# A decoder on eight cores: cross-attention terms stored once and placed in long rows, and some first loads on ACT's queue

## The chip, the cores and the metric

The kernel runs on the 8 cores of one Trainium2 chip. The batch of 64 sequences is split, 8 to a core; the cores share no data. A core has five engines that run side by side, each through a list of its own: TensorE (PE, with its weight loads as PEld), VectorE (DVE), ScalarE (ACT), GpSimd (POOL) and SyncE (SP, which here only issues DMAs); 16 DMA engines move what is issued. The metric is the device time in microseconds (us) of the slowest core.

## The reference, cut to what matters

Two decoder layers on x (64 x 128 x 128), with a context of 120 keys for each sequence:

```python
x = x + ssm_gate(layernorm(x))                    # FFT convolution, gelu gates
x = x + cross_attention(layernorm(x), ctx, mask)  # 16 heads of 8, softmax
x = x + low_rank_ffn(layernorm(x))                # gelu
x = x + self_attention(layernorm(x))              # distance bias, softmax
x = x + linear_attention(layernorm(x), ctx)       # elu + 1, layernorm inside
x = x + fp4_swiglu(layernorm(x))                  # blocks of 16, quantised
```

The change is in the cross-attention of the first layer:

```python
Q, K, V = heads(q @ wq.T + bq), heads(k @ wk.T + bk), heads(v @ wv.T + bv)
scores = einsum("bhqd,bhkd->bhqk", Q, K) / sqrt(8)
weights = softmax(where(mask == 0, -1e9, scores))
```

## The kernel before, in words

A core works on its 8 sequences in G = 4 groups of two (GB = 2, W = 256 columns); the keys are made in two halves of H2 = 512 columns, that is of two groups each. Stages are written as small functions for one engine each, and a table `ORDER` lists for every engine the order in which the stages of all groups stand (`keys.1` is stage keys, half 1; `peaks.213` is group 2, sequence 1, unit 3; the digit behind @ is a bank of PSUM). The table is written out by hand, one string for each engine, so a stage that waits holds up all that stands behind it on its engine. SP's list is the order of its DMA issues.

The scores are formed in bf16 out of split numbers: a query and a key are each cut into a high, a middle and a low term (`query_high` on ACT, L1274; a subtraction on POOL, `query_left`, L1472; `query_mid` on ACT, L1278; `query_low` on POOL, L1476; the keys likewise at L1264, L1464, L1268, L1468). Six products of terms are kept, so 6 x 16 = 96 rows (PR) stand side by side in `q6` and `k6`, with the 8 pairs of heads along the row. To get there the terms go through DRAM: `store_keys` (L1536) and `store_queries` (L1557) write each term as often as it is needed (three, two or one times) into `s_k` and `s_q`, and `place_keys` (L1549, four transfers for each half) and `place_queries` (L1565, one for each group) read them back into the new shape. All pieces of a placement are 512 B long:

```python
src = bass.AP(q_dram.tensor, q_dram.offset + g * W,
              [[B * L, PR], [PR * B * L, PAIRS], [1, W]])
sp.dma_start(q6[0:PR, g], src).then_inc(q_placed[g % 2], 16)
```

With `q6` and `k6` filled, TensorE computes `peaks` (L622 adds the mask's penalty, L626 the products; 8 units of four heads for each group), and DVE takes each unit's row maxima (`peak`, L1001). The maxima are split (`shifts`, `shift_rests`), turned by TensorE, stored and placed into 4 more rows of `q6` (`store_shifts` L1571, `place_shifts` L1579), against which rows of ones stand in `k6`: DVE makes these (`head_ones`) and ACT issues their one DMA (`place_ones`). Then `scores` (L645, L649) gives shifted scores, and ACT takes the exponent (`exps`, L1302). `values` (L604), `kv_rows` (L770, L771) and `kv_sums` (L780) are TensorE's work for later stages, done between.

Ahead of it lie the first layer's convolution and gates: `spectra` (L552), `products` on DVE, `inverse` (L567, L568), `gates` and `mixes` (L522), `finals` (L514), the residual `add0`, and a layer norm, turned by TensorE (L505), from which `queries` (L522) are computed. `table_step` (L1115 and following) is DVE's preparation of the FP4 weights of the last stage, spread over the table; it reads `gu_low` and `gu_high`.

Of the kernel before, what the change touches and what calls it, by code (L numbers as in the profile page):

```python
# [22 lines left out]
P = 128  # L23
CORES = 8
B, L, D = 64 // CORES, 128, 128
LC = 120
# [3 lines left out]
H2 = B * P // 2  # L30
NH, HD = 16, 8
PAIRS = NH // 2
TERMS = 6
PR = 2 * HD * TERMS
# [15 lines left out]
def run(engine, stages, banks=None):  # L50


    for step in ORDER[engine].split():
# [9 lines left out]
        keys.0@0 keys.1@1 taps_sum@2 taps_spectrum@3 any_rows@2 spectra.0@0 turn0.0@3 spectra.1@4 turn0.1@5  # L63
        spectra.2@6 turn0.2@0 inverse.0@7 spectra.3@2 gates.0@7 mixes.0@5 inverse.1@6 inverse.2@0 finals.0@6
        gates.1@2 mixes.1@0 gates.2@6 mixes.2@2 turn0.3@0 finals.1@6 inverse.3@2 finals.2@6 turn1.0@0 mixes.3@5
        queries.0@0 gates.3@6 values.0@2 values.1@0 turn1.1@7 turn1.2@3 pen_turn@4 queries.1@7 queries.2@3
        kv_rows.0@7 kv_rows.1@6 kv_rows.2@5 finals.3@4 kv_rows.3@3 peaks.000@4 peaks.001@0 values.2@2
        peaks.002@1 peaks.003@7 peaks.010@0 kv_sums.0@4 peaks.011@1 values.3@7 turn1.3@6 peaks.012@0 peaks.013@1
        peaks.100@6 queries.3@0 kv_sums.1@4 peaks.101@2 peaks.102@1 peaks.103@6 turn_shifts.0@3 peaks.110@5
        peaks.111@4 peaks.112@3 peaks.113@7 peaks.200@6 peaks.201@5 peaks.202@1 peaks.203@4 peaks.210@3  # L70
        peaks.211@0 peaks.212@7 peaks.213@6 scores.000@5 scores.001@2 scores.002@1 scores.003@5 scores.010@4
        scores.011@2 scores.012@3 scores.013@0 turn_shifts.1@4 weigh.00@5 peaks.300@3 peaks.301@6 peaks.302@5
        weigh.01@0 peaks.303@6 peaks.310@3 peaks.311@5 peaks.312@0 turn_raw.00@4 turn_raw.01@2 scores.100@6
        turn_shifts.2@7 peaks.313@1 scores.101@4 turn_on.00@6 turn_on.01@2 scores.102@7 scores.103@3
        scores.110@6 scores.111@2 project.0@7 scores.112@3 weigh.10@1 scores.113@3 scores.200@2 scores.201@1
        scores.202@3 scores.203@7 turn_shifts.3@2 weigh.11@6 scores.210@2 scores.211@7 turn2.0@6 scores.212@3
# [145 lines left out]

def blocks(ap):
    return ap.rearrange("p (n k) -> p n k", k=QB)


def seqs(row):

# [121 lines left out]
def decoder(nc, A):  # L350
# [143 lines left out]
    with nc.Block() as block:  # L494
# [716 lines left out]
        def _(act):  # L1211
            def applies(norm, out, values):
                return lambda g: norm.apply_act(act, g, out(g), values(g), own)
# [460 lines left out]
```

## Time and profile before

| | us |
|---|---|
| median of 3 runs (all three: 173.03, 174.11, 174.29) | 174.11 |
| the profiled execution | 174.95 |
| its span on the slowest core, 4 | 173.2 |
| spans of cores 0 to 7 | 171.4, 169.8, 170.2, 167.8, 173.2, 169.6, 170.7, 166.3 |
| busy on core 4: PE, DVE, ACT, POOL | 138.1, 124.3, 121.4, 80.1 |
| first peaks (L622) on core 4 | 42.89 |
| first exponent (L1302) on core 4 | 61.58 |

The rows below are from the profiled execution, and from core 4 where no core is named. A row of an engine's list reads: start, length, engine, line, operation, out<-in, count, and in brackets the idle time before it and what ended it. The tile names are those of the program: a line that belongs to a helper serves several stages, and the tiles tell which.

### The profile page before, as it was taken

To read this page: it belongs to the slowest core of one execution; us is meant where nothing else is said; L and a number is where in the kernel's file an instruction comes from. 1 tells how busy PE (TensorE), PEld (TensorE's weight loads), DVE (VectorE), ACT (ScalarE), POOL (GpSimd) and SP (SyncE) were. 2 spreads that over 40 slices of the span, in tenths; PEclk is the share of its full clock that TensorE was granted. 3 is DMA by queue.
4 is the path that set the end of the run, shared out by engine and by line. 5 is a ranking of instruction groups with operands and counts; after the bars stand their busy time and mean duration, and the time that the engine had idled before them with its cause. 6 is when DMAs were issued, how large, how long until landed. Compare 5 with 4: busy or idle time off the path is not lost.

```text
span 173.2 us, 3356 instructions; the slowest of 8 cores (166.3 to 173.2 us)
## 1 busy us (share of the span) xinstructions
PE 138.1 (80%) x1078; PEld 98.0 (57%) x1078; DVE 124.3 (72%) x406; ACT 121.4 (70%) x309; POOL 80.1 (46%) x125
## 2 busy tenths in 40 slices
PE   0098998894929999999999979698886467984973
PEld 0037887662717666777687643586764243553763
DVE  0763999742935997986562863686899978899780
ACT  8737576886433274488999799988976397868551
POOL 8234796999200300013011163404365768899900
PEclk9999999999996999999999999999999969999699
DMA  3898328068589150000000000000000000000011
GB/s 119 150 277 325 87 74 170 13 199 237 147 187 146 35 149 16 4 9 6 6 0 4 2 0 4 0 0 0 6 0 0 0 0 0 0 2 2 30 34 62
DMA packets 14584, 10.83 MB, mean 63 GB/s; under 512 B 1605, under 2 KB 13670, under 8 KB 14566
## 3 DMA queue, kind: packets, MB, share of 16 engines
q1 hardware_dynamic: 14434, 10.48, 23.7%
q10 hardware_dynamic: 132, 0.13, 0.6%
q8 instruction: 9, 0.15, 0.4%
q14 instruction: 9, 0.07, 0.2%
HBM read 6.74 MB, written 3.74 MB: 60 GB/s over the span
## 4 chain that ended last, share of the span: by engine, by line
PE 46%; DVE 17%; ACT 17%; DMA 8%; issue 7%; POOL 2%; SPq 1%; DVEq 0%; POOLq 0%
PE bank L664 5%; PE bank L645 4%; PE bank L649 4%; PE bank L522 4%; DMA all_keys<-in_all_keys 3%; DVE nm L1001 3%; DMA q<-s_q 3%; ACT xn L280 3%; DVE wide L975 3%; PE bank L622 3%; PE bank L846 3%; PE bank L626 2%; PE bank L594 2%; PE bank L505 2%; PE bank L826 2%
## 5 line engine op out<-in xcount | busy, mean ns | idle before, releaser
L270 POOL TENSOR_TENSOR n_rs<-n_mv,neg_half 128x2 f32<-128x2 f32 x28 | 20.0, 719 | 57.6 <-DVE n_mv L265 56.3
L1001 DVE TENSOR_REDUCE nm<-bank 128x4 f32<-128x480 f32 x32 | 19.3, 650 | 8.6 <-PE bank L626 8.6
L280 ACT ACTIVATE xn<-x,n_nb,n_rs 128x128 f32<-128x128 f32 x40 | 17.5, 492 | 7.3 <-DVE n_nb L274 7.3
L1302 ACT ACTIVATE probs<-bank 120x512 f32<-120x512 f32 x32 | 16.7, 614 | 6.5 <-PE bank L649 6.2
L622 PE MATMUL bank<-pen,identb 128*128 128x480 bf16 x32 | 12.3, 383 | 5.9 <-issue 3.2
L826 PE MATMUL bank<-guT,xT 128*128 128x352 f32 x32 | 12.3, 527 | 4.8 <-ACT dnT L1370 3.3
L957 DVE TENSOR_TENSOR x<-bank,x 128x256 f32<-128x256 f32 x12 | 5.0, 420 | 12.6 <-PE bank L690 7.0
L257 DVE BATCH_NORM_STATS2 n_st<-x 128x6 f32<-128x128 f32 x48 | 11.4, 279 | 2.8 <-DMA x<-in_x 2.5
L649 PE MATMUL bank<-q,k 100*128 100x128 bf16 x128 | 12.4, 218 | 0.0
L626 PE MATMUL bank<-k,q 96*128 96x240 bf16 x64 | 12.3, 274 | 0.0
L645 PE MATMUL bank<-penT,identb 128*128 128x512 bf16 x32 | 12.2, 381 | 0.1
L649 PEld LDWEIGHTS bank<-q,k 100*128 100x128 bf16 x128 | 9.9, 97 | 3.9
L826 PEld LDWEIGHTS bank<-guT,xT 128*128 128x128 f32 x32 | 6.6, 220 | 9.0 <-issue 4.7
L1221 ACT COPY xT<-bank 128x256 f32<-128x256 f32 x24 | 8.6, 368 | 3.8 <-PE bank L505 3.6
L1455 POOL TENSOR_TENSOR x<-x,all_rows 128x256 f32<-128x256 f32 x12 | 9.2, 784 | 4.1 <-ACT xn L280 2.1
L522 PE MATMUL bank<-xT,all_late 128*128 128x256 f32 x24 | 7.5, 402 | 2.9 <-ACT xT L1221 2.8
L846 PE MATMUL bank<-dnT,hT 128*128 128x128 f32 (+1 forms) x48 | 7.3, 299 | 2.5 <-ACT hT L1386 2.5
L505 PE MATMUL bank<-all_first,xn 128*128 128x128 f32 x40 | 8.1, 286 | 1.4 <-ACT xn L280 1.2
L594 PE MATMUL bank<-all_keys 128*128 128x512 f32 x2 | 2.1, 1142 | 8.8 <-DMA all_keys<-in_all_keys 8.8
L626 PEld LDWEIGHTS bank<-k,q 96*128 96x128 bf16 x64 | 6.5, 101 | 4.0 <-issue 0.6
L664 PE MATMUL bank<-probs,vbd 120*32 120x128 f32 x256 | 8.6, 276 | 0.0
L846 PEld LDWEIGHTS bank<-dnT,hT 128*128 128x128 f32 (+1 forms) x48 | 6.5, 209 | 3.2 <-issue 2.3
(235 smaller groups left out, 410.5 us busy)
## 6 DMA issues: line engine op xcount, KB each, us to landing
k<-s_k SPq DMA_DIRECT2D x8, 192.0 KB, 6.5
q<-s_q SPq DMA_DIRECT2D x4, 384.0 KB, 6.1
all_late<-in_all_late SPq DMA_DIRECT2D x1, 883.0 KB, 10.1
s_k<-k SPq DMA_DIRECT2D x2, 384.0 KB, 5.0
s_q<-q SPq DMA_DIRECT2D x4, 192.0 KB, 3.2
x<-in_x SPq DMA_DIRECT2D x4, 128.0 KB, 4.5
s_k<-k SPq DMA_DIRECT2D x2, 256.0 KB, 4.9
s_q<-q SPq DMA_DIRECT2D x4, 128.0 KB, 2.9
```

Of the source, the lines that this page charges most:

```text
L270: pool.tensor_tensor(self.rs[:, g, :], self.mv[:, g, :, 1], self.half[:], ALU.pow).then_inc(self.rstd_ready, 1)
L280: last = act.activation(out[:, b, :], x[:, b, :], ACT.Identity, bias=self.nb[:, g, b:b + 1], scale=self.rs[:, g, b:b + 1])
L522: columns.mark(pe.matmul(out[:, 0:W], weight, value, start=True, stop=True), what, g)
L622: pe.matmul(out[:, 0:4 * LC].rearrange("p (h k) -> p h k", h=4), identb[:], pen[:].unsqueeze(1).broadcast_to([P, 4, LC]), start=True, stop ...
L626: last = pe.matmul(out[:, 2 * t * LC:2 * (t + 1) * LC].rearrange("p (h k) -> p h k", h=2), q6[0:PR, g, pair, b * L:(b + 1) * L], k6[0:PR, ...
L645: pe.matmul(out[:].rearrange("p (h q) -> p h q", h=4), identb[:], penT[:].unsqueeze(1).broadcast_to([P, 4, P]), start=True, stop=False)
L649: last = pe.matmul(out[:, at:at + P], k6[0:NR, g, h // 2, h % 2, b * P:(b + 1) * P], q6[0:NR, g, h // 2, b * L:(b + 1) * L], start=False, ...
L664: last = pe.matmul(out[32 * t:32 * t + 32, half_ * P:(half_ + 1) * P], vbd[:, j, 32 * h:32 * h + 32], probs[:, j % 2, h, :], start=(two_ = ...
L826: pe.matmul(out[:, 0:IN], xT[:, g, b * P:(b + 1) * P], guT[:, i, :], start=True, stop=True).then_inc(gu_made, 1)
L846: last = pe.matmul(out[:, b * P:(b + 1) * P], hT[0:n, j % 2, f, :], dnT[0:n, f, :], start=(f == 0), stop=(f == 2))
L1001: dve.tensor_reduce(nm[:, g, b, :, 2 * i:2 * i + 2].rearrange("p j s -> p s j"), banks.of["peak", u][:, 0:4 * LC].rearrange("p (s j k) -> ...
L1302: act.activation(probs[:, j % 2, 4 * i:4 * i + 4, :].rearrange("p h q -> p (h q)"), banks.of["score", u][0:LC, :], ACT.Exp, scale=float(HD ...
```

## The change

Each term is stored once (128 x 512 for a key, 128 x 256 for a query term). To make the rows long, the columns of wq and wk and their biases are put in the order of the dimension within a head pair first, so that the 8 pairs of one dimension stand together in DRAM. `place_keys` becomes 24 transfers of 8 rows of 8 KB, 12 for each half, and `k6` changes its layout. `place_queries` becomes three transfers for each group, one for each term, that read the term three, two or one times over; a row has 4 KB. `place_shifts` becomes one transfer instead of two, `place_parts` one instead of three. The rows of ones come from DRAM (`load_ones`, on SP), and `head_ones` and `place_ones` go. ACT issues the loads of x for groups 1 and 3 and of the first weights; the two loads of the gate weights, `load_gu_low` and `load_gu_high`, stand behind `store_queries.32` and `place_queries.30`. POOL's `x_scaling` gets a wait for the scores. The tables of all engines are new.

```diff
-    q_dram = nc.dram_tensor("s_q", [P, TERMS, B * L], BF16).ap()
-    k_dram = nc.dram_tensor("s_k", [P, TERMS, B * P], BF16).ap()
+    q_dram = nc.dram_tensor("s_q", [G, 3, 2 * HD, PAIRS * W], BF16).ap()
+    k_dram = nc.dram_tensor("s_k", [2, 3, 2 * HD, PAIRS * H2], BF16).ap()
...
-    k6 = sb("k6", [P, G, PAIRS, 2, W], BF16)
+    k6 = sb("k6", [P, 2, 2, PAIRS, H2], BF16)
...
+            def load_ones():
+                sp.dma_start(k6[PR:NR].rearrange("p i j s w -> p i (j s w)").bitcast(F32),
+                             A["heads"].unsqueeze(1).broadcast_to([4, 2, PAIRS * H2])).then_inc(ones_placed, 16)
...
             def store_keys(i, n):
...
+                sp.dma_start(k_dram[i, n].rearrange("d (s w) -> (d s) w", w=H2), k3[:, i, n]).then_inc(k_stored[n], 16)
+
+            def place_keys(i, t):
+                n = KEY_TERMS[t]
+                sp.wait_ge(k_stored[n], 16 * (i + 1))
...
+                for j in range(2):
+                    at = (2 * t + j) * HD
+                    sp.dma_start(k6[at:at + HD, i, j].rearrange("d s w -> d (s w)"),
+                                 k_dram[i, n, j * HD:(j + 1) * HD]).then_inc(k_placed, 16)
+
+            def store_queries(g, n):
...
+                sp.dma_start(q_dram[g, n].rearrange("d (s w) -> (d s) w", w=W), q3[:, g % 2, n]).then_inc(q_stored[n], 16)
+
+            def place_queries(g, n):
                 at, m = (0, 3, 5)[n], 3 - n
...
-                sp.dma_start(q6[0:PR, g], src).then_inc(q_placed[g % 2], 16)
+                sp.dma_start(q6[2 * HD * at:2 * HD * (at + m), g].rearrange("p s w -> p (s w)"),
+                             q_dram[g, n].unsqueeze(0).broadcast_to([m, 2 * HD, PAIRS * W])).then_inc(q_placed[g % 2], 16)
...
-                for b in range(GB):
-                    sp.dma_start(q6[PR:NR, g, :, b * L:(b + 1) * L],
-                                 n_dram[g * GB + b].rearrange("t j s q -> (t j) s q")).then_inc(n_placed[g % 2], 16)
+                sp.dma_start(q6[PR:NR, g].rearrange("p s w -> p (s w)"), n_dram[g]).then_inc(n_placed[g % 2], 16)
...
-            def place_ones():
-                act.wait_ge(ones_ready, 1)
...
             run("scalar", {
+                "load_first": load("all_first", w["all_first"], first_loaded), "load_x": load_x,
```

The tables move these stages. On DVE, `table_step.00` to `.02` go from between the query biases of groups 0 and 1 to behind `peak.211`. On TensorE, `keys.1` goes from the second place to behind `queries.0`; `values.0` to `.3`, `queries.2` and `.3`, `kv_rows.3`, `kv_sums.0` and `.1` stand between the first peaks of group 0 and those of group 1; `scores.000` stands behind `peaks.211`, where it stood behind `peaks.213`.

The first place is SP's queue from the stores of group 0's queries to its first placements (q, k are the tiles of the terms and of the 96 rows, s_q and s_k the scratch in DRAM; L1557 `store_queries`, L1536 `store_keys`, L1565 `place_queries`). Before:

```order
L1557 DMA s_q<-q 128x256
L1557 DMA s_q<-q 128x2x256
L1557 DMA s_q<-q 128x3x256
L1536 DMA s_k<-k 128x3x512
L1557 DMA s_q<-q 128x256
L1565 DMA q<-s_q 96x8x256
L1557 DMA s_q<-q 128x2x256
L1536 DMA s_k<-k 128x2x512
```

After (L1562 `store_queries`, L1544 `store_keys`, L1555 `place_keys`, L1569 `place_queries`):

```order
L1562 DMA s_q<-q 128x256
L1555 DMA k<-s_k 8x4096 x2
L1562 DMA s_q<-q 128x256 x2
L1544 DMA s_k<-k 128x512
L1569 DMA q<-s_q 48x1x2048
L1569 DMA q<-s_q 32x1x2048
L1569 DMA q<-s_q 16x2048
L1544 DMA s_k<-k 128x512
L1555 DMA k<-s_k 8x4096 x10
L1562 DMA s_q<-q 128x256 x2
L1544 DMA s_k<-k 128x512
```

The first store of the second half's keys (128x512) now stands ahead of the placements of group 0's queries, and ten placements of keys ahead of the stores of group 1's queries.

The second place is TensorE around `queries.0`. Before (L567 and L568 `inverse.3`, L514 `finals.2`, L505 `turn1.0`, the first L522 `mixes.3`, the second `queries.0`, the third `gates.3`, L604 `values`):

```order
L567 MATMUL bank<-all_early,duo 128x128
L568 MATMUL bank<-all_early,duo 128x128
L567 MATMUL bank<-all_early,duo 128x128
L568 MATMUL bank<-all_early,duo 128x128
L514 MATMUL bank<-all_early,duo 128x128 x2
L505 MATMUL bank<-all_first,xn 128x128 x2
L522 MATMUL bank<-two,all_early 128x256
L522 MATMUL bank<-xT,all_early 128x256
L522 MATMUL bank<-xT,all_first 128x256
L604 MATMUL bank<-all_early,all_keys 128x128 x4
```

After (the first L529 `mixes.2`, the second `queries.0`, L574 and L575 `inverse.3`, L601 `keys.1`, the last L529 `mixes.3`, L779 and L780 the begin of `kv_rows.0`):

```order
L529 MATMUL bank<-two,all_early 128x256
L529 MATMUL bank<-xT,all_early 128x256
L574 MATMUL bank<-all_early,duo 128x128
L575 MATMUL bank<-all_early,duo 128x128
L574 MATMUL bank<-all_early,duo 128x128
L575 MATMUL bank<-all_early,duo 128x128
L601 MATMUL bank<-ctx_last,all_keys 128x512
L529 MATMUL bank<-two,all_early 128x256
L779 MATMUL bank<-b_parts,ones 128x256
L780 MATMUL bank<-all_late,all_keys 128x256
```

inverse.3 and mixes.3 moved from before queries.0 to behind it, finals.2 to behind kv_rows.0, and keys.1 came from the front of the list.

## Rows read from the trace of the kernel before

**Rows 1.** The page's head: the span of the slowest core and the spread of all.

```profile
span 173.2 us, 3356 instructions; the slowest of 8 cores (166.3 to 173.2 us)
```

**Rows 2.** Exponents of the cross-attention, core 4 and core 7: min/median/max ns, first and last start.

```profile
L1302 ACT ACTIVATE probs<-bank x32: 585/606/672, 61.6 to 92.0; 120x512 f32<-120x512 f32 x32
...
L1302 ACT ACTIVATE probs<-bank x32: 583/608/667, 55.2 to 85.5; 120x512 f32<-120x512 f32 x32
```

**Rows 3.** The chain of waits on core 4, from the query bias to the first score (L645).

```profile
31.58 0.49 DVE one L995
32.10 0.41 ACT q L1274
...
34.80 2.34 DMA s_q<-q
37.16 5.48 DMA q<-s_q
...
60.95 0.37 PE bank L645
```

**Rows 4.** TensorE on core 4; last a window: length, busy time, clock, DMA share, GB/s.

```profile
10.70 1.91 PE L594 MATMUL bank<-ctx_last,all_keys 128*128 128x512 f32 x2
...
28.08 0.39 PE L567 MATMUL bank<-all_early,duo 128*128 128x128 f32 x2
...
42.89 0.36 PE L622 MATMUL bank<-pen,identb 128*128 128x480 bf16 x1 [2.57 <-DMA q<-s_q]
...
51.30 0.53 PE L622 MATMUL bank<-pen,identb 128*128 128x480 bf16 x1 [3.25 <-issue]
...
8.80:31.50 22.70, 21.46 (x99) 1.00 0.63 178
```

**Rows 5.** Core 7: the chain at the high query term, and TensorE at the first peak.

```profile
30.02 0.41 ACT q L1274
...
39.01 0.36 PE L622 MATMUL bank<-pen,identb 128*128 128x480 bf16 x1 [0.76 <-DMA q<-s_q]
```

**Rows 6.** ACT on core 4: the key of the second half and its high term.

```profile
34.15 0.69 ACT L1263 ACTIVATE w_a<-bank,all_keys 128x512 f32<-128x512 f32 x1
34.87 0.62 ACT L1264 CAST k<-w_a 128x512 bf16<-128x512 f32 x1
```

**Rows 7.** SP's queue on core 4: four placements of keys.

```profile
24.64 1.88 SPq L1549 DMA_DIRECT2D k<-s_k  x4
```

**Rows 8.** DMA: packets of a queue; issues with KB each and median us to landing.

```profile
q10 hardware_dynamic: 132, 0.13, 0.6%
...
k<-s_k SPq DMA_DIRECT2D x8, 192.0 KB, 6.5
q<-s_q SPq DMA_DIRECT2D x4, 384.0 KB, 6.1
...
gu_high<-in_gu_high SPq DMA_DIRECT2D x1, 256.0 KB, 8.9
...
s_q<-q SPq DMA_DIRECT2D x4, 64.0 KB, 2.5
```

**Rows 9.** Windows on core 4: length, busy time of PE, PEld, DVE, ACT, POOL, clock, DMA share, GB/s.

```profile
14.50:15.50 1.00, 1.00 (x6) 1.00 (x5) 0.18 (x1) 0.49 (x2) 1.00 (x2) 1.00 0.97 391
...
51.30:61.00 9.70, 9.63 (x56) 6.54 (x57) 7.13 (x15) 2.49 (x9) 1.34 (x2) 0.82 0.61 105
61.00:81.00 20.00, 19.95 (x282) 14.56 (x283) 17.76 (x50) 13.53 (x31) 1.82 (x2) 1.00 0.13 35
```

**Rows 10.** DVE on core 4: first steps of the weight tables, and nine peaks in a row.

```profile
32.05 0.68 DVE L1115 TENSOR_REDUCE w_am<-gu_high 128x32 f32<-128x512 f32 x1
32.77 0.99 DVE L1117 TENSOR_SCALAR w_sc<-w_am 128x32 f32<-128x32 f32 x1
33.79 0.35 DVE L1119 RECIPROCAL w_rs<-w_sc 128x32 f32<-128x32 f32 x1
...
55.77 5.16 DVE L1001 TENSOR_REDUCE nm<-bank 128x4 f32<-128x480 f32 x9
```

More of the change, by code:

```diff
@@ L62 @@
     "tensor": """
[L63 to L72, printed above, removed]
@@ new lines @@
+        keys.0@0 taps_sum@1 spectra.0@2 taps_spectrum@1 pen_turn@3 spectra.1@4 turn0.0@1 turn0.1@0 turn0.2@5
+        spectra.2@6 gates.0@2 inverse.0@1 spectra.3@4 turn0.3@6 mixes.0@1 inverse.1@5 any_rows@4 finals.0@6
+        mixes.1@5 gates.1@4 gates.2@6 gates.3@5 inverse.2@4 finals.1@5 turn1.0@6 mixes.2@4 queries.0@5
+        inverse.3@4 keys.1@5 mixes.3@4 kv_rows.0@6 finals.2@1 kv_rows.1@4 finals.3@1 turn1.1@5 kv_rows.2@0
+        queries.1@5 peaks.000@3 peaks.001@1 peaks.002@5 peaks.003@6 peaks.010@3 peaks.011@1 turn1.2@2
@@ new lines @@
+        kv_rows.3@7 peaks.012@2 turn1.3@6 kv_sums.0@3 queries.2@1 queries.3@6 values.0@2 peaks.013@1 kv_sums.1@6
+        values.1@4 values.2@1 values.3@0 peaks.100@3 turn_shifts.0@6 peaks.101@0 peaks.102@1 peaks.103@4
+        peaks.110@7 peaks.111@0 peaks.112@1 peaks.113@6 peaks.200@7 peaks.201@4 peaks.202@0 peaks.203@1
+        peaks.210@3 peaks.211@6 scores.000@7 scores.001@4 scores.002@0 scores.003@7 scores.010@1 scores.011@3
+        peaks.212@6 peaks.213@7 turn_shifts.1@1 scores.012@0 scores.013@3 peaks.300@1 peaks.301@0 weigh.00@6
@@ L1211, in _, with load, load_x @@
         def _(act):
+            def load(name, dst, loaded):
+                return lambda: act.dma_start(dst[:], A[name]).then_inc(loaded, 16)
+            def load_x(g):
+                act.dma_start(rows(g), A["x"][:, g * GB:(g + 1) * GB, :]).then_inc(x_loaded[g], 16)
             def applies(norm, out, values):
@@ L1400, in _ @@
                 "xT2": copies(turned, "turn2", xT2_ready, lambda g: xT[:, g]),
-                "rank": copies(columns, "rank", rank_ready, lambda g: one[:, g]), "place_ones": place_ones, "ffn_gelu": ffn_gelu,
+                "rank": copies(columns, "rank", rank_ready, lambda g: one[:, g]), "ffn_gelu": ffn_gelu,
                 "low": copies(low_made, "low", low_ready, lambda g: two[:, g]),
@@ L1584, in place_parts @@
                 sp.wait_ge(*pool_own.done("parts_zeros"))
-                for i in range(3):
-                    sp.dma_start(parts[i:i + 1, :], part[:, i, :]).then_inc(parts_placed, 16)
+                sp.dma_start(parts[0:3, :], part[:]).then_inc(parts_placed, 16)
             def store(g):
@@ L1618, in constants @@
         "dist": np.minimum(np.abs(pos[None, :] - pos[:, None]), 10).astype(np.float32) * np.float32(0.01),
-        "iota": np.broadcast_to(f32(pos), (NS, L)),
+        "heads": np.where(heads, bf16_ones, np.uint32(0)).view(np.float32), "iota": np.broadcast_to(f32(pos), (NS, L)),
     }
```

305 lines of the change are left out of this document (148 added, 157 removed).

## The prediction

> **What bounds the kernel now.** I read the list of cores first. The span is that of the slowest core, and the cores differ by 7 us although they run one program [rows 1]. The second view, the exponents of the cross-attention on the slowest and on the fastest core, says where that difference arises [rows 2]: from the first exponent to the end there are 173.2 - 61.6 = 111.6 us on core 4 and 166.3 - 55.2 = 111.1 us on core 7 (the other six give the same within 0.6). What comes after the first exponent is a fixed tail; what a change does is done ahead of it, apart from work that it pushes behind that point. So I forecast the start of the first score on the slowest core, 60.95 us [rows 3], and then the tail.
>
> The chain of waits, third, shows what leads there: the query is made at 31.58, its high term is cut at 32.10, the stores of its terms land 2.34 us after 34.80, and the one placement of all six combinations, issued at 37.16, takes 5.48 us. TensorE's own list [rows 4] shows both holes: 2.57 us before the first peak at 42.89, and 3.25 us before the peaks of group 1 at 51.30, which the trace calls "issue" but which ends when that group's placement has come. Before them TensorE is nearly full: 21.46 us of work in the 22.7 us from 8.8 to 31.5. Core 7 is the counter-example [rows 5]: its high term is cut at 30.02 and its first peak starts at 39.01, 3.9 us ahead of core 4. Queries that come 2 us sooner bring the peaks forward nearly twice that there.
>
> **The change part by part.**
>
> *Front of TensorE.* keys.1 goes behind queries.0, and so do inverse.3, mixes.3 and finals.2; gates.3 and pen_turn come ahead. From the rows: 1.91 for keys.1, 4 pairs of some 0.22 = 0.89 for inverse.3, and about 0.44 each for the other two, less 0.44 and 0.27: TensorE has about 3.0 us less to do before queries.0 ends [rows 4]. It cannot all be gained, since the queries also wait for the layer norm between DVE, GpSimd and ACT. Of the 3.0 I take 2.2: high term at 29.9 instead of 32.10, which is where core 7 has it. Bounds 0.5 and 3.0.
>
> *Loads.* x and the first weights on ACT's queue cost ACT three issues and save SP three. TensorE starts when the keys' load lands, at 8.83, not x's; I take no change. The ones rows now come from DRAM; DVE loses two small instructions and ACT one DMA, none of them on the chain.
>
> *keys.1 and SP's queue.* This is a new wait. store_keys.10 now stands ahead of the first placement of the queries on SP, and it waits for ACT's high key term of the second half. That needs inverse.3 (0.89), keys.1 (1.91), then 0.69 and 0.62 on ACT [rows 6]; counted from the end of queries.0, 31.58 - 2.2 = 29.4: 29.4 + 0.9 + 1.9 + 0.7 + 0.6 = 33.5. So SP reaches place_queries.00 at about 34.0, against 37.16 before. Behind it in the queue stand all other placements, so whoever waits for queries waits for these keys as well. Without that wait the low term, cut about 2.2 us earlier than now, and landed 2.5 us after its store, would allow 34.9 for the last of the three placements; the wait on keys.1 is therefore covered today with 0.5 us to spare, and costs its excess if keys.1 slips.
>
> *Number of DMAs.* Four issues of key placements take SP 1.88 us, 0.47 each [rows 7]. There are now 24 of them instead of 8, and 12 query placements instead of 4: 24 x 0.47 = 11.3 us more on SP, less 2 of parts and 4 of shifts, 2.8. Ten of the key placements (4.7 us) stand between the placements of group 0 and the stores of group 1, and two of those wait for the middle key term (cut at about 35.9, landed at about 39.7). That brings SP to the stores of group 1 at about 42, and to the last placement of group 1, behind store_queries.20, at about 46.5, landing later than 51 only if the transfer takes over 4.5 us.
>
> *Bytes and rows.* Stores shrink: 128 KB for each key term instead of 384, 256 and 128, and 64 KB for each query term, which landed in 2.5 us [rows 8]. Placements carry the same bytes (1.5 MB of keys, 384 KB for each query group) in rows of 8 KB and 4 KB instead of 512 B. Rows of 512 B are dear: the key placements took 6.5 us for 192 KB and the query ones 6.1 for 384 KB. With long rows the core moved 391 GB/s at a share of 0.97, 25.2 GB/s for each of 16 busy engines [rows 9].
>
> *How many engines.* No row says directly over how many of the 16 engines one transfer is spread. The nearest is the transfer into the four ones rows, alone on its queue: 128 KB are 128 packets of 1 KB, and the queue has 132 [rows 8]. Four more, one for each of the four rows it writes, looks like a transfer cut by its outermost rows with one closing packet for each piece. If so, a placement that reads one term three times over, with the copy outermost, is cut into three pieces, the one with two copies into two, and the keys' 8 rows into eight. Then the 192 KB of high copies run as three streams of 64 KB and the 128 KB of middle copies as two of 64 KB. At 25.2 GB/s one stream takes 2.6 us, two on the same engine 5.2. Spread over 16 engines, the whole 384 KB would take 1.0 us. These are the two ends of the unknown price: 1.0 and 5.2 us of transfer, with some 2 us of landing around either (64 KB, over all partitions, landed in 2.5). I take the few streams, since the one row that bears on it shows pieces equal to rows.
>
> The Trainium skill, page "DMA: Bandwidth & Descriptors", section "Why a DMA increments its semaphore by 16 and not by 1", says that a transfer uses the largest number of engines up to 16 that divides the slowest dimension of both its sides, and always the lowest-numbered ones; its "Rules for kernel authors" warn of exactly a leading broadcast of few copies. The 132 packets agree with it. By that rule these placements get three, two and sixteen engines, the same first ones, and the time is the forecast below; without it, it is the first rival.
>
> *The sum with few streams.* Group 0: issued at 34.0, 34.4 and 34.9, landed at 34.9 + 5.2 less the overlap of 0.5 plus about 1.0 of landing, 40.5; TensorE is ready for it at 38.1 (values.0 and .1 and kv_rows.3, which stood before the peaks, now follow peaks.000). First peak 40.5 instead of 42.89: 2.4 us gained. Group 1: last issue 46.5, behind key placements on the same engines, landed at 51.2 to 52.8; the peaks of group 1 start there, instead of 51.30. Group 2 then has its own round trip on the same engines: landed at 58.3 to 60.7, the lower end at 25.2 GB/s, the higher at nine tenths of it. After its landing six units of group 2 stand before the first score (before, eight did), 0.41 us each on TensorE: 60.8 to 63.2. The rate measured with long rows is the nearer one, so I take 60.8, 0.1 us sooner than now. The hole at group 1 is not closed but moved, and half of it appears again before group 2.
>
> *Tail.* Behind the first score now come two units of peaks (2 x 0.573 = 1.15 us on DVE, 0.82 on TensorE) and three steps of the weight tables, 0.68 + 0.99 + 0.35 = 2.0 us of DVE, which lay before at 32 us in DVE's idle time [rows 10]. In the 20 us from 61 to 81 TensorE is busy 19.95 and DVE 17.76 [rows 9]: TensorE's 0.82 us are added in full, DVE's 3.2 go into 2.2 us of slack, so about 1.0. I take 0.8 for both, as they overlap; bounds 0 and 1.3. The upper half of the gate weights is now loaded at about 50 us; it landed in 8.9 us before and would be there at 59, before DVE reads it at 62: hidden, and 1 us dearer if the queue is late.
>
> Sum: -0.1 + 0.8 = +0.7 us on the span, 173.2 to 173.9. The profiled execution took 174.95, 1.75 more than its span, and lies 0.84 above the median of the three runs, 174.11. So I forecast 174.11 + 0.7 = **174.8 us**. With the ends of its terms this case alone runs from 172.5 to 177.
>
> **The rivals.**
>
> *First: the placements are spread well* (all engines, or the low ones are otherwise empty). Then group 0 is there at about 37, TensorE is the bound and starts its peaks at 38.1; group 1 is there at 48 to 48.5; fourteen peaks at DVE's 0.573 follow, 8.0 us, and the first score starts near 56.5, 4.4 us sooner; less 0.8 for the tail, and nothing for group 2, which is issued at about 50. That is 174.11 - 3.6 = 170.5 us, or 169 if SP's queue runs 1.5 us faster than I think. For it: the long rows, core 7, where queries 2 us sooner gave the whole program 7 us less, and the 51.3 to 61 us stretch, in which DVE works 7.13 of 9.7 us [rows 9] and would be followed, not led. Against it: the 132 packets.
>
> *Second, slower: the low engines become a queue.* Place: the stretch from 41 to 61. Each store of a query term must land before its placement is issued, and its share on the first engines stands behind key placements, 768 KB a half cut into eight, 96 KB or 3.9 us for each of these, and behind the copies of the group before. From the point at which that adds more than about 1 us for each of groups 1 and 2, the peaks of 200 start after 60.7, and the gate weights land behind them, 1 us late. With 63.2 for the first score, +2.3, and a tail of 1.3, it is 174.11 + 3.6 = 177.7 us. For it: query placements already took 6.1 us to land, and keys 6.5. In the stretch from 51.3 the granted clock was 0.82 on average after the 3.25 us hole, the matmuls there longer (0.53 instead of 0.36); another hole would bring another such stretch. Against: the bytes of the stores shrink by half.
>
> *Third: the order of the front gains nothing,* since queries.0 waits for the norms. Then everything of the first 43 us stays, and with few streams the time is near 176.5; this is inside the second's range and shares its chance.
>
> **How the numbers follow.** Forecast 0.42, first rival 0.32, second and third together 0.26. One per cent, 1.7 us, is about what a measurement of this kernel can tell from no change: faster means under 172.4, slower over 175.8. The first rival gives 0.32 of faster and the forecast's low end 0.04; slower takes the 0.26 and 0.06 of the forecast's high end; the rest, 0.32, is the same. The range reaches from the first rival's 169.3 to the second's 178.0.
>
> **What would show it.** Right: first peak at 40 to 41 on the slowest core, a wait on a query placement before the peaks of group 1 near 52 and before those of group 2, 8 KB and 4 KB rows in few streams, so landing times of 5 us or more for the 192 and 128 KB placements, span less first exponent 112. Wrong: landing times near 3 us and peaks without a hole (first rival), or a high term still cut at 32 (third).

## The result, and the profile after

The changed kernel took 194.0 us (median of 6 runs, 191.78 to 195.17) against 173.78 for the kernel before (6 runs): ratio 1.112, 95% interval 1.1035 to 1.1203. It is 20 us slower, far outside the range given.

Some executions of a kernel run some per cent longer than the rest, and the ratios leave these out (a kernel with too few others has its time without a ratio); the profiled execution, 195.17, is one of them, so the rows below are of core 4 where they name none, whose span of 186.9 us lies among those of the other five runs (185.4 to 192.3). First the head of the page, which answers to [rows 1]:

```profile
span 193.4 us, 3397 instructions; the slowest of 8 cores (185.2 to 193.4 us)
```

The exponents of the cross-attention on core 4 (min/median/max ns, first and last start), beside [rows 2]:

```profile
L1312 ACT ACTIVATE probs<-bank x32: 592/605/688, 73.2 to 105.9; 120x512 f32<-120x512 f32 x32
```

The first exponent stands at 73.2 instead of 61.6, and 186.9 - 73.2 = 113.7 us follow it, 2.1 more than before. Core 4 was the slowest core before and is among the fastest now, so its 13.7 us are not the whole loss: over the eight cores the first exponent comes 14.3 us later in the median, and the stretch from it to the end is 3.2 us longer. Most of the loss lies, as the prediction had placed it, ahead of the first exponent. The chain of waits on core 4 through that stretch (start, length, what), as [rows 3]:

```profile
29.90 0.41 ACT q L1284
...
31.51 2.83 DMA s_q<-q
...
51.82 0.41 ACT q L1284
52.25 5.39 DMA s_q<-q
57.66 0.71 SPq L1569
...
61.10 7.22 DMA q<-s_q
```

The high term of group 0 is cut at 29.90 instead of 32.10: the front gained its 2.2 us. Then come landings. Before, the store of the low term, 192 KB with its copies, took 2.34 us; now a store of 64 KB takes 2.83 and later 5.39, and the last placement of group 2 lands after 7.22. TensorE's list on core 4 shows what stands behind that, as [rows 4]:

```profile
43.77 0.56 PE L629 MATMUL bank<-pen,identb 128*128 128x480 bf16 x1 [6.97 <-DMA k<-s_k]
...
44.53 0.60 PE L629 MATMUL bank<-pen,identb 128*128 128x480 bf16 x1
...
51.98 0.37 PE L629 MATMUL bank<-pen,identb 128*128 128x480 bf16 x1
...
57.92 0.36 PE L629 MATMUL bank<-pen,identb 128*128 128x480 bf16 x1 [3.47 <-issue]
...
68.41 0.56 PE L629 MATMUL bank<-pen,identb 128*128 128x480 bf16 x1 [5.19 <-DMA q<-s_q]
```

First peak at 43.77 after 6.97 us of nothing, group 1 at 57.92 (before 51.30), group 2 at 68.41 after another 5.19, where before there was no hole at all. The row of 43.77 names k<-s_k, but SP had issued the second half's keys from 36.03 on, which needs the first half's to be there; what came last for this wait was the placement of the queries, issued at 33.24. After each long hole TensorE runs for some 3 to 4 us at the lower of its two clocks (granted 0.50 from 44 to 47 us, in the windows below): the product of the mask takes 0.60 us at 44.53 and 0.37 at 51.98. SP's queue on core 4 (start, length with the waits inside, what, how often):

```profile
33.24 2.22 SPq L1569 DMA_DIRECT2D q<-s_q  x3
...
36.03 9.13 SPq L1555 DMA_DIRECT2D k<-s_k  x10
45.25 2.62 SPq L1562 DMA_DIRECT2D s_q<-q  x2
...
52.62 0.44 SPq L1569 DMA_DIRECT2D q<-s_q  x1
```

The ten key placements, which I had at 4.7 us and a short wait, take 9.13, and the last placement of group 1 goes out at 52.62. Windows of core 4 (length; busy PE, PEld, DVE, ACT, POOL; granted clock; DMA share; GB/s), beside [rows 9]:

```profile
36.00:43.80 7.80, 0.83 (x5) 0.44 (x4) 1.10 (x8) 2.98 (x7) 3.82 (x14) 0.83 0.44 107
44.00:47.00 3.00, 3.00 (x13) 1.69 (x12) 2.02 (x4) 0.67 (x2) 0.00 (x0) 0.50 0.45 113
...
65.00:66.00 1.00, 0.00 (x0) 0.00 (x0) 0.00 (x0) 0.00 (x0) 0.00 (x0) 0.54 0.17 62
66.00:67.00 1.00, 0.00 (x0) 0.00 (x0) 0.00 (x0) 0.00 (x0) 0.00 (x0) 0.50 0.12 48
67.00:68.00 1.00, 0.00 (x0) 0.00 (x0) 0.00 (x0) 0.00 (x0) 0.00 (x0) 0.50 0.09 31
```

These are the rows that say why. From 65 to 68 us the whole core waits for the placement of group 2, and 0.17, 0.12 and 0.09 of 16 engines are busy: 2.7, 1.9 and 1.4 of them. Each of these few moves 22 to 25 GB/s, near the rate of the forecast. In the crowded stretch from 36 to 43.8 a busy engine moves 107 / (0.44 x 16) = 15 GB/s; there 206 of the 334 packets are under 2 KB, so this isn't the rate of the long rows alone. The DMA rows of core 4 from 30 to 75 us (KB each, us to landing where the trace has it):

```profile
q<-s_q SPq DMA_DIRECT2D x4, 192.0 KB
q<-s_q SPq DMA_DIRECT2D x4, 128.0 KB
...
s_n<-nT SPq DMA_DIRECT2D x1, 16.0 KB, 7.0
```

A store of shifts of 16 KB takes 7.0 us to land; the kernel with wide placements (a_rows, below) has 1.8 for the same store.

### The profile page after: what moved, and what is told of

It is laid out like the page before. It is cut to its first block, busy times and chain, and to the rows that moved or that the text cites. A ratio compares the mean times of both kernels' runs of the same rounds, so it can differ in the third digit from the quotient of the medians.

```text
span 193.4 us, 3397 instructions; the slowest of 8 cores (185.2 to 193.4 us)
## 1 busy us (share of the span) xinstructions
PE 143.9 (74%) x1078; PEld 101.7 (53%) x1078; DVE 126.0 (65%) x404; ACT 121.7 (63%) x309; POOL 79.1 (41%) x125
## 4 chain that ended last, share of the span: by engine, by line
PE 50%; ACT 16%; DMA 15%; DVE 6%; issue 5%; SPq 4%; POOL 3%; DVEq 0%
PE bank L673 5%; DMA s_q<-q 4%; PE bank L529 4%; PE bank L629 4%; PE bank L653 4%; PE bank L633 4%; PE bank L658 4%; DMA all_keys<-in_all_keys 4%; DMA q<-s_q 4%; PE bank L855 3%; DMA k<-s_k 3%; ACT xn L288 3%; PE bank L512 3%; PE bank L559 2%; PE bank L835 2%
## 5 line engine op out<-in xcount | busy, mean ns | idle before, releaser
L278 POOL TENSOR_TENSOR n_rs<-n_mv,neg_half 128x2 f32<-128x2 f32 x28 | 19.4, 700 | 78.9 <-DVE n_mv L273 70.8
L1004 DVE TENSOR_REDUCE nm<-bank 128x4 f32<-128x480 f32 x32 | 20.4, 654 | 22.4 <-PE bank L633 20.8
L629 PE MATMUL bank<-pen,identb 128*128 128x480 bf16 x32 | 16.0, 499 | 18.5 <-DMA k<-s_k 6.9
L633 PE MATMUL bank<-k,q 96*128 96x240 bf16 x64 | 16.2, 346 | 0.0
L629 PEld LDWEIGHTS bank<-pen,identb 128*128 128x128 bf16 x32 | 4.0, 124 | 20.9 <-issue 20.0
L633 PEld LDWEIGHTS bank<-k,q 96*128 96x128 bf16 x64 | 8.0, 125 | 6.9 <-issue 4.5
L855 PE MATMUL bank<-dnT,hT 128*128 128x128 f32 (+1 forms) x48 | 8.6, 340 | 2.5 <-ACT hT L1390 2.4
L673 PE MATMUL bank<-probs,vbd 120*32 120x128 f32 x256 | 10.0, 304 | 0.0
L601 PE MATMUL bank<-all_keys 128*128 128x512 f32 x2 | 2.1, 1140 | 10.1 <-DMA all_keys<-in_all_keys 10.1
L855 PEld LDWEIGHTS bank<-dnT,hT 128*128 128x128 f32 (+1 forms) x48 | 7.6, 242 | 3.7 <-ACT hT L1390 3.5
```

Source lines behind the costliest of these rows:

```text
L278: pool.tensor_tensor(self.rs[:, g, :], self.mv[:, g, :, 1], self.half[:], ALU.pow).then_inc(self.rstd_ready, 1)
L629: pe.matmul(out[:, 0:4 * LC].rearrange("p (h k) -> p h k", h=4), identb[:], pen[:].unsqueeze(1).broadcast_to([P, 4, LC]), start=True, stop ...
L633: last = pe.matmul(out[:, 2 * t * LC:2 * (t + 1) * LC].rearrange("p (h k) -> p h k", h=2), q6[0:PR, g, pair, b * L:(b + 1) * L], k6[0:PR, ...
L673: last = pe.matmul(out[32 * t:32 * t + 32, half_ * P:(half_ + 1) * P], vbd[:, j, 32 * h:32 * h + 32], probs[:, j % 2, h, :], start=(two_ = ...
L855: last = pe.matmul(out[:, b * P:(b + 1) * P], hT[0:n, j % 2, f, :], dnT[0:n, f, :], start=(f == 0), stop=(f == 2))
L1004: dve.tensor_reduce(nm[:, g, b, :, 2 * i:2 * i + 2].rearrange("p j s -> p s j"), banks.of["peak", u][:, 0:4 * LC].rearrange("p (s j k) -> ...
```

## The experiments

The theory: the 20 us come from the placements' few streams, that is from the copies being outermost. The rivals: the long rows themselves, the new order of the lists, the larger number of issues on SP, the loads on ACT's queue; and, later, a feedback by which a late placement holds up the terms of the next group. Kernels named a_ keep the order of the changed kernel, those named b_ have that of the kernel before. The kernel before, measured beside them each time, took 173.2 to 174.3.

| kernel | what is placed, and how | us | ratio, 95% interval |
|---|---|---|---|
| changed kernel | copies outermost; keys 24 x 8 rows | 194.0 | 1.112 (1.104 to 1.120) |
| a_mid16 | only the middle term's copies apart | 184.7 | 1.059 (1.053 to 1.066) |
| a_q16 | each copy by itself | 177.0 | 1.015 (1.005 to 1.024) |
| a_rows, measured again | copies innermost, same transfers | 175.2 | 1.007 (1.003 to 1.010) |
| b_few | the changed kernel's transfers | 188.0 | none (one run) |
| b_q16 | those of a_q16 | 181.7 | 1.042 (1.037 to 1.047) |
| b_rows6 | copies innermost; keys 12 transfers | 175.0 | 1.004 (1.001 to 1.008) |
| b_copies | stored as often as needed, wide, long rows | 178.8 | 1.026 (1.017 to 1.035) |
| b_loads | as before; three loads on ACT | 174.7 | 1.002 (0.998 to 1.006) |

**a_q16: each copy by a transfer of its own.**

```diff
-                sp.dma_start(q6[2 * HD * at:2 * HD * (at + m), g].rearrange("p s w -> p (s w)"),
-                             q_dram[g, n].unsqueeze(0).broadcast_to([m, 2 * HD, PAIRS * W]))
+                for c in range(at, at + m):
+                    sp.dma_start(q6[2 * HD * c:2 * HD * (c + 1), g].rearrange("p s w -> p (s w)"),
+                                 q_dram[g, n])
```

> The changed kernel, with each copy of a query term placed by a transfer of its own (16 rows of 4 KB) in place of one transfer that reads the term two or three times: six placements for each group, same bytes, same order. Few-streams theory (a placement with the copy outermost uses three or two engines, and all that stands behind it on these waits): the placement of group 0 lands 3 to 4 us after its issue in place of 8, first peak at 39 to 41 in place of 42 to 44, and the time falls by 6 to 12 us, to 182 to 188; the key placements of 8 rows stay. Order theory (SP's list makes each group wait for the next one's stores): three issues more for each group, the time stays at 192 to 196. Long-row theory (4 KB rows are slow whatever the engines): landing stays near 8, time 192 to 196.

Measured 177.0. The row of its query placements (KB each, median us to landing):

```profile
q<-s_q SPq DMA_DIRECT2D x24, 64.0 KB, 2.3
```

TensorE's first peaks of groups 0 and 1 on its slowest core:

```profile
38.10 0.36 PE L629 MATMUL bank<-pen,identb 128*128 128x480 bf16 x1 [1.16 <-DMA k<-s_k]
...
51.67 0.56 PE L629 MATMUL bank<-pen,identb 128*128 128x480 bf16 x1 [4.93 <-issue]
```

24 placements of 64 KB land in 2.3 us, the first peak is at 38.10. The same bytes in rows of the same length are fast as soon as 16 rows are outermost; the long rows and the order fall as main causes.

**a_mid16: only the middle term's two copies apart.** The same edit for n = 1 alone.

> The changed kernel, with the middle query term's two copies placed by two transfers of 16 rows, the high term's three copies still by one with the copy outermost: 64 KB on each of three engines in place of 128 KB on two and 64 on a third. Few-streams theory, with the cost going by the bytes of the most loaded engine: about half of the gain of a_q16 (17 us), so 183 to 188. If any placement in few streams costs the same, whatever its bytes: 189 to 194. If only the two-copy one matters: 177 to 180.

Measured 184.7, between the two as foreseen from the bytes of the most loaded engine. TensorE's first peaks of groups 0, 1 and 2 on core 4, each earlier than in the changed kernel:

```profile
41.33 0.55 PE L629 MATMUL bank<-pen,identb 128*128 128x480 bf16 x1 [4.43 <-DMA k<-s_k]
...
53.68 0.36 PE L629 MATMUL bank<-pen,identb 128*128 128x480 bf16 x1 [2.05 <-issue]
...
61.53 0.36 PE L629 MATMUL bank<-pen,identb 128*128 128x480 bf16 x1 [2.46 <-DMA q<-s_q]
```

**a_rows: nothing but the order of the rows.**

```diff
-                             q_dram[g, n].unsqueeze(0).broadcast_to([m, 2 * HD, PAIRS * W]))
+                             q_dram[g, n].unsqueeze(1).broadcast_to([2 * HD, m, PAIRS * W]))
...
-                    at = (2 * t + j) * HD
-                    sp.dma_start(k6[at:at + HD, i, j]
+                    first = 2 * HD * at + j * HD * m + t - at
+                    sp.dma_start(k6[first:first + HD * m - m + 1:m, i, j]
```

> The changed kernel with nothing altered but the order of the 96 rows: the copies of a query term stand next to each other for each dimension, so the placement reads 16 dimensions first and the copies second; the key rows are placed to match (8 rows with a step between them). The number of transfers, their bytes, their row lengths and the order of all engines are those of the changed kernel. Few-streams theory: the query placements use all engines, landing 2 to 3 us; the time is that of a_q16 (177.0) or less, since SP issues 12 DMAs fewer than there: 174 to 177. Rival, that splitting the placements helped by something else (smaller transfers, earlier first copies): 185 to 194.

> a_rows once more, unchanged, in more rounds, since its first interval [1.002, 1.022] leaves open whether anything is left of the loss: with all query placements wide the new order is 1 to 2 per cent slower than the kernel before if the tail behind the first exponent, 1.8 us longer on the average of the cores, is a cost of the order; and within half a per cent if that was chance of one execution.

Measured 176.0, and 175.2 in the longer measurement. This is the decisive pair: as many transfers (80 issues on SP in both), the same bytes, row lengths and lists as the changed kernel, and 19 us less. Its DMA rows (KB each, median us to landing):

```profile
q<-s_q SPq DMA_DIRECT2D x4, 192.0 KB, 3.5
q<-s_q SPq DMA_DIRECT2D x4, 128.0 KB, 3.0
...
s_n<-nT SPq DMA_DIRECT2D x4, 16.0 KB, 1.8
```

192 and 128 KB land in 3.5 and 3.0 us. The stores, which the edit doesn't touch, land sooner too. Their rows on the slowest core, first of the changed kernel and then of a_rows:

```profile
s_k<-k SPq DMA_DIRECT2D x6, 128.0 KB, 4.4
s_q<-q SPq DMA_DIRECT2D x12, 64.0 KB, 3.3
```

```profile
s_k<-k SPq DMA_DIRECT2D x6, 128.0 KB, 2.3
s_q<-q SPq DMA_DIRECT2D x12, 64.0 KB, 2.0
```

The slowest of the three key stores issued between 28 and 60 us takes 7.2 to 8.3 us on the eight cores of the changed kernel and 2.2 to 2.6 on those of a_rows. TensorE's first peaks of groups 0 and 1 on its slowest core, 7, where 6.97 and 3.47 us of waiting have become 1.37 and 2.63:

```profile
38.58 0.36 PE L629 MATMUL bank<-pen,identb 128*128 128x480 bf16 x1 [1.37 <-DMA q<-s_q]
...
49.86 0.56 PE L629 MATMUL bank<-pen,identb 128*128 128x480 bf16 x1 [2.63 <-issue]
```

And the exponents there, from 59.5 on instead of 73.2:

```profile
L1312 ACT ACTIVATE probs<-bank x32: 592/606/691, 59.5 to 90.8; 120x512 f32<-120x512 f32 x32
```

**b_few, b_q16 and b_rows6: the same transfers in the old order.** The tables of before, with six key placements for each one there and three query placements (b_q16: six) for one.

> The order of all engines of the kernel before, with the transfers of the changed one (terms stored once; 24 key placements of 8 rows; three query placements for each group, with copies outermost); the loads are issued as before. Few-streams theory: the long landing times come along with the transfers: 183 to 192. Order theory: 173 to 176, as before. Long-row theory: 183 to 192.

> The order of the kernel before, terms stored once, one transfer of 16 rows of 4 KB for each copy of a query term, key placements of 8 rows. With b_few (188.7) it differs by the query placements alone. Few-streams theory: the query placements cost nearly all of b_few's loss: 174 to 178. If the 24 key placements on eight engines were the larger part: 182 to 187.

> The order of the kernel before with the transfers of a_rows6: terms stored once, three query placements for each group over 16 streams, six key placements for a half. Against b_few (188.7) and b_q16 (181.7) it has the same bytes stored, fewer issues and wide query placements. Few-streams theory with SP's issues as the second cost: 174 to 178; if long rows are a gain of their own once the streams are wide, 171 to 174.

188.0, 181.7 and 175.0. So the transfers bring some 14 of the 20 us along without any of the new order (b_few, one run). b_q16 was outside what I expected of it. Its query placements are wide, but there are 24 of them: SP issues those of groups 1 and 2 from 44.15 to 50.0, the second half's keys behind them until 55.6, and the last of these lands 6.42 us after its issue (core 7). The peaks of group 2 wait for it:

```profile
61.77 0.56 PE L627 MATMUL bank<-pen,identb 128*128 128x480 bf16 x1 [8.33 <-DMA k<-s_k]
```

b_rows6 has half the key issues and three query placements for each group, and equals the kernel before within half a per cent.

**a_shift and a_early: is it what the late placement holds up?** In the changed kernel ACT's middle term of group 1 comes at 47.11, because ACT waited 7.3 us for a layer norm's shift, which stands on DVE behind the first peaks of group 0; the queries of groups 2 and 3 stand behind the same peaks on TensorE. Both hold-ups were taken away by moving steps in the tables:

```diff
-  vector: query_bias.1 shift1.2 peak.000 peak.001 shift1.3 ... peak.012 query_bias.2 query_bias.3 peak.013
+  vector: query_bias.1 shift1.2 shift1.3 query_bias.2 query_bias.3 peak.000 peak.001 ... peak.012 peak.013
-  tensor: queries.1 peaks.000 ... peaks.011 turn1.2 kv_rows.3 peaks.012 turn1.3 kv_sums.0 queries.2 queries.3
+  tensor: queries.1 turn1.2 turn1.3 queries.2 queries.3 peaks.000 ... peaks.011 kv_rows.3 peaks.012 kv_sums.0
```

(a_shift has the move of shift1.3 alone.)

> The changed kernel with one step moved on DVE: the layer norm's shift of group 3 ahead of the first two peaks of group 0, behind which it stood. In the changed kernel ACT waits 7.3 us for it (46.33) with the middle term of group 1's query behind it (47.11), while DVE waits for the late placement of group 0. Theory of the feedback (a late placement holds up the next groups' terms, which makes their placements late): the middle term is cut near 41, the placement of group 1 lands 3 to 5 us sooner, and the time falls to 188 to 191. Rival, that the next placement is bound by the few streams and SP's list anyway: 192 to 195.

> The changed kernel with the queries of groups 2 and 3 (their turns and products on TensorE, shift and bias on DVE) ahead of the peaks of group 0, behind whose late placement they stood; transfers and SP's list unchanged. Theory of the feedback: the high term of group 2, cut at 51.8 behind those peaks, comes near 42, SP no longer waits for it, the placements of groups 1 and 2 are issued 3 to 5 us sooner and the first exponent comes 4 to 6 sooner: 187 to 190. Rival, that the next placements are bound by the few streams and SP's ten key placements: 191 to 195.

a_shift has one time to set beside these, 191.8; the changed kernel has 191.78 to 194.16. a_early gave 191.9 (1.1035, interval 1.098 to 1.109): 2 us of 20 at the most. The feedback theory falls, the rival stands. The chain of waits of a_early on core 2, its DMA pieces between 35 and 66 us:

```profile
35.02 8.00 DMA s_k<-k
...
44.42 3.27 DMA s_q<-q
...
49.21 7.03 DMA s_q<-q
...
58.98 6.76 DMA q<-s_q
```

The terms are there (the high one of group 2 is cut at 41.26), and 25.1 of the 30.7 us from 35.02 to 65.74 are landings: 8.00 for a store of keys, 3.27 and 7.03 for stores of 64 KB, and 6.76 for the placement. The stores have 128 rows outermost and are not narrow themselves. Such stores land in 2.0 and 2.3 us in the median where the placements are wide (a_rows). That fits one reading, for which no row names the engines: a store's share on the placements' few engines stands behind the placements issued ahead of it. So the cost grows from group to group.

**What is left with wide placements.** Five kernels tried to take the last one or two per cent; b_tables looks at the tail.

> As a_q16 (177.0 us: one transfer for each copy of a query term), and on SP's queue the stores and placements of group 1's and the stores of group 2's queries ahead of six of the ten key placements of the second half and of store_keys.12's followers; all other lists unchanged. Theory that the remaining hole before the peaks of group 1 (4.9 us, ending at 51.7) comes from stores that queue behind key placements of 8 rows on the eight lowest engines (a store issued at 41.3 landed at 46.6): the store lands in about 2.5 us, the hole shrinks by 3 to 4, and the time falls to 172.5 to 174.5. Rival, that the hole is bound by when group 1's query terms are cut (the low one near 42 us) and by SP's round trips: at most 1 us, 176 to 177.

> As a_rows (176.0), and on SP's queue the stores and placements of group 1's queries stand ahead of the key placements of the middle term of the second half. Theory that the rest of the loss is SP's list (a placement of keys that waits for its store holds the stores of group 1's queries, cut 4 us earlier, up): the hole of 2.6 us before the peaks of group 1 goes, first exponent 2 us sooner, 172.5 to 174.5. Rival, that the hole moves to group 2 as in a_q16_o, since the sum of SP's issues stays: 175 to 177.

> As a_rows, and the keys of a half are placed by six transfers (24, 16 and 8 rows for each of the two head parities) in place of twelve; 12 DMA issues fewer on SP in all, still eight streams each. Theory that SP's issues (0.41 us each) and the waits between them make the hole before the peaks of group 1: 2 to 4 us less hole than a_q16, 172 to 175. Rival, that the eight streams of the keys make it: the same bytes on the same engines, 175 to 177.

> The transfers of a_rows6 (terms once, copies innermost, six key placements for a half), with SP's list put in the order in which things are needed: the keys of the first half ahead of the first queries, those of the second half between the stores of group 1's queries, twelve issues fewer than a_rows. Theory of SP's list and issues as the rest of the loss: no hole over 1.5 us, first exponent at 54 to 56 on the slowest core, 169 to 172. Rival, that the eight streams of the keys hold up the stores that stand behind them: holes of 2 to 3 us stay, 174 to 177.

> The order of the kernel before with the transfers of a_rows6 (b_rows6, 174.95, ratio 1.004), and on SP's queue the six key placements of the second half moved ahead of the placements of group 2's queries, the low section right behind its store. Theory: b_rows6 has one hole left, 4 us before the peaks of group 2 (it ends at 54 when the last key placement has landed); issued 3 to 4 us sooner it shrinks to 1 to 2, and the time is 171 to 173, ahead of the kernel before. Rival, as in a_rows_o: the wait passes from the keys to the placement of group 2's queries behind them and the time stays at 174 to 176.

> The kernel before, with the first three steps of the weight tables moved on DVE from 32 us to behind the peak of group 2's unit 211, where the changed kernel has them (the fourth step follows them). It tests the size of the tail's term: by the forecast 0.5 to 1 us slower, 174.5 to 175; if DVE has no slack there at all, 2 us, 176; if the tail's growth of 1.7 us in a_q16 has another cause, no change.

a_q16_o measured 179.0 (1.024, 1.017 to 1.032), a_rows_o 179.9 (1.034, 1.028 to 1.040), a_rows6_o 182.9 (1.052, 1.043 to 1.060), b_rows6_o 176.2 (1.013, 1.007 to 1.020): none gained. a_rows_o was clearly slower than the kernel whose list it changed (1.007 for a_rows); for the other three the intervals or the single times lie too close to say more. a_rows6 has one time to set beside these, 181.6, 6 us above a_rows, though SP issues 12 DMAs fewer. a_rows6 merges key placements; in the four others the edit is a piece of SP's list, as in a_rows_o:

```diff
-  store_keys.11 place_keys.10 place_keys.13 place_keys.15 place_keys.11 place_keys.14 store_queries.10 store_queries.11
-  store_keys.12 store_queries.12 place_queries.10 place_queries.11 store_queries.20 place_queries.12
+  store_keys.11 place_keys.10 place_keys.13 store_queries.10 place_keys.15 store_queries.11 store_keys.12
+  store_queries.12 place_queries.10 place_queries.11 place_queries.12 place_keys.11 place_keys.14 store_queries.20
```

TensorE of a_rows_o on core 0, and then of b_rows6 and of b_rows6_o on core 7, at the first peaks where a hole stands:

```profile
47.30 0.38 PE L629 MATMUL bank<-pen,identb 128*128 128x480 bf16 x1 [0.59 <-ACT kv L1357]
...
54.91 0.56 PE L629 MATMUL bank<-pen,identb 128*128 128x480 bf16 x1 [3.87 <-DMA q<-s_q]
```

```profile
39.31 0.36 PE L627 MATMUL bank<-pen,identb 128*128 128x480 bf16 x1 [0.71 <-DMA q<-s_q]
...
53.45 0.56 PE L627 MATMUL bank<-pen,identb 128*128 128x480 bf16 x1 [3.69 <-DMA k<-s_k]
```

```profile
48.30 0.36 PE L629 MATMUL bank<-pen,identb 128*128 128x480 bf16 x1 [1.58 <-issue]
...
56.08 0.56 PE L629 MATMUL bank<-pen,identb 128*128 128x480 bf16 x1 [3.16 <-DMA q<-s_q]
```

The hole before group 1 goes in a_rows_o (0.59) and stands before group 2 (3.87); in b_rows6_o the wait passes from the keys (3.69) to the queries behind them (3.16). The hole moves. That it does so because the sum of issues and waits on SP stays is argued, not shown. In a_rows6_o the small rows of biases, issued at 27.99 right behind two key placements, held TensorE up for 5.00 us (core 0):

```profile
34.13 0.37 PE L778 MATMUL bank<-b_parts,ones 128*128 128x256 bf16 x1 [5.00 <-DMA b_parts<-b_part]
...
51.09 0.36 PE L628 MATMUL bank<-pen,identb 128*128 128x480 bf16 x1 [1.82 <-ACT kv L1356]
...
58.94 0.56 PE L628 MATMUL bank<-pen,identb 128*128 128x480 bf16 x1 [4.12 <-DMA q<-s_q]
```

b_tables moved the three table steps on DVE as the changed kernel has them: 0.999 (0.995 to 1.003), no cost.

**b_loads and b_copies.**

> The kernel before, with the loads of x for groups 1 and 3 and of the first weights issued by ACT on its queue, where the changed kernel has them, and nothing else. Forecast: no change, 173 to 175, since TensorE starts when the keys have landed. Rival: the keys' load is issued three issues sooner on SP and the start comes 0.5 to 1 us earlier: 172.5 to 173.5; or ACT's first work is late: 175.

> The order of all engines of the kernel before, with terms stored as often as needed and placed in long rows over many partitions (one query placement of 96 rows of 4 KB for each group, two of 48 rows of 8 KB for a half of the keys). Few-streams theory: wide transfers with a few large rows, landing 3 to 4 us in place of 6: 170 to 173. Order theory: 172 to 175. Long-row theory: 180 to 190.

b_loads: 1.002 (0.998 to 1.006), no change, as forecast. b_copies, with placements that are wide and rows that are long, was slower (1.026, interval 1.017 to 1.035) than the kernel with rows of 512 B; its stores are split in two, 12 DMA issues more on SP for the queries. Long rows are not a gain here by themselves. a_copies is the same transfers in the new order:

> The changed kernel's order of all engines, but each term is stored again as often as it is needed, in long rows, and a group of queries is placed by one transfer of 96 rows of 4 KB, a half of the keys by two of 48 rows of 8 KB. Few-streams theory: all transfers are wide again; landing near 3 to 4 us, no long holes before the peaks, 170 to 178. Order theory: SP's list is shorter but its waits stay (store_queries.20 ahead of the last placement of group 1): 180 to 188. Long-row theory: rows are as long as in the changed kernel, so 188 to 196.

It has one time to set beside these, 187.1, 8 us above b_copies. So the new order is not free with every set of wide transfers: it bears those of a_rows (175.2) and less well those of a_rows6 (181.6) and a_copies (187.1). The number of issues doesn't explain it, for SP issues 80 DMAs in a_rows, 68 in a_rows6 and 70 in a_copies. The cause stays open.

## Why the prediction was wrong, step by step

*Front of TensorE*: right. The high term was forecast at 29.9 and is cut at 29.90 (core 4). *Loads*: right (b_loads). *keys.1 and SP's queue*: right; SP reaches the first placement at 33.24 (forecast 34.0), no new wait.

*How many engines*: right, and against the change. The 132 packets of [rows 8] had been read as pieces by outermost rows; 2.7, 1.9 and 1.4 busy engines at the end of group 2's placement, and a_rows, where the order of the rows alone is changed, bear it out. The Trainium skill, page "DMA: Bandwidth & Descriptors", section "Why a DMA increments its semaphore by 16 and not by 1", has the number of engines follow from the slowest dimension of both sides; the trace of a_rows agrees, with 3.5 us of landing for the 192 KB.

*The sum with few streams* is the step that failed. I gave each group its own bytes at 25.2 GB/s on the most loaded engine, once, and let everything else land as before. Forecast and measured starts of the peaks: group 0 at 40.5 and 43.77, group 1 at 51.2 to 52.8 and 57.92, group 2 at 58.3 to 60.7 and 68.41; against the lower ends, on which the forecast rests, the error grows by 3.4 us with each group. What was left out is the wait of the stores. They are wide and so need the placements' few engines too; their landing stretches there, and the next placement waits for the store. So each group pays the queue twice: the store of the middle key term landed after 8.3 us (core 4) where I allowed 3.8, and stores of query terms after 2.83 to 7.03 (core 4 and a_early's chain) where I took 2.5. I had taken landings from rows of a kernel in which no such queue existed. The rate of an engine is the smaller part: 15 GB/s in the crowded stretch, but 22 to 25 at the end of group 2's placement, where 25.2 was forecast.

*Number of DMAs*: the price of an issue was too high (0.29 us in the median for a key placement, 0.47 taken) and the wait between too short; SP reached the stores of group 1 at 45.25 (42 forecast), for the same store of the middle key term.

*Bytes and rows*: that rows of 512 B are dear was read from 6.1 and 6.5 us of landing and is not borne out; b_rows6, with long rows and wide query placements, is at 1.004.

*Tail*: 0.8 forecast; on core 4 it grew by 2.1, and in a_rows, where the holes are small, the tails of the eight cores are 112.2 to 115.2, 113.2 in the mean, 1.7 more than before. That part comes with the new order, since b_rows6 has 110.9 to 112.3; but not from the table steps to which I gave most of it (b_tables). The narrow placements add to it: b_few has 112.4 in the mean, b_rows6 111.2. Which part of the order it is stays open.

*The first rival* had the first peaks at 38.1; a_q16, its case, has 38.10. It did not give 170.5 but 177: the hole before group 1 (4.93 us, group 1 at 51.67 instead of 48 to 48.5) and the tail took it all. *The second rival* named the right mechanism, the right place and the right sign; I gave it a chance below 0.26 and a price of 3.6 us in all, where the run shows 20, with the peaks of group 2 7.7 to 10.1 us behind the sum above. The clock made it dearer: after each hole the peaks ran at the lower clock (granted 0.50) for 3 to 4 us, 0.60 instead of 0.37 a product.

## What to carry to other kernels

Before a transfer is given longer rows, look at what stands outermost in it: with a copy of two or three put there, under three engines were busy while the core waited for the placement, while the same copy put inside, with the rows of the other operand arranged to match, let 192 KB land in 3.5 us. A queue on a few engines is not paid once: here the stores, which are spread over all engines, waited too (up to 8.3 us instead of 2.6 for the same store), and in a chain of store, wait, place every link paid. And where one engine issued 80 transfers, moving them about moved the hole.

## What the runs showed of the hardware that was not expected

A busy DMA engine moved 25 GB/s in one stretch of the kernel before and 15 GB/s in a crowded one of the changed kernel, where rows of 4 and 8 KB were mixed with many packets under 2 KB. Rows of 4 and 8 KB in place of 512 B gave no gain where the query placements were wide (b_rows6 1.004, b_copies 1.026). A placement of 8 key rows with a step of several partitions between them cost SP 0.61 us to issue (median of 24, a_rows) where one with adjacent rows cost 0.29 (changed kernel).
